# Attention scores in the graph stage, a float32 product for the linear part, and the adjacency stored in pieces

### What does this kernel compute?

```python
attn = jnp.einsum('bnhd,bmhd->bnmh', q, k) * scale          # q, k, v: projections of x
attn = attn.at[b_idx, loc_src, loc_dst].add(edge_attr @ We + be)
attn = jax.nn.softmax(attn, axis=2)
out = jnp.einsum('bnmh,bmhd->bnhd', attn, v).reshape(n_total, hid) @ Wo + bo
...
context = jnp.einsum('bhnd,bhne->bhde', k, v)                # the linear part
out = jnp.einsum('bhnd,bhde->bhne', q, context) / denom
return out.transpose(0, 2, 1, 3).reshape(b, n, h * d) @ w_out.T + b_out
...
summed = jax.ops.segment_sum(x[src], dst, num_segments=x.shape[0])   # the second layer
```

### What was edited?

The scores of the attention are made in the graph stage: its queries and keys are loaded there, TensorE makes them between the groups, ScalarE scales and evicts them, and they are stored in HBM. The attention stage loads them, and GpSimd adds them to the bias table, from which VectorE takes the maximum. The linear part's product is done in float32, without splits, on queries and a matrix stored once; both output biases enter it as a product with a row of ones instead of an addition by GpSimd. The one-hot rows that VectorE made for every fourth group are made by ScalarE like the others. The adjacency is stored in 16 pieces in the attention stage instead of at once at the end of the graph stage.

```diff
@@ build_graph
-    PIECES = (2, 4, 6, 8)
+    MIXED = (1, 2, 3, 4)
+    SCORED = (7, 8)
...
-        Mh, Ml = (ph.sb(n, [P, PAIRS, D], F32R) for n in ("Mh", "Ml"))
-        mqh, mql = (ph.sb(n, [P, DC, BLK], F32R) for n in ("mqh", "mql"))
+        M = ph.sb("M", [P, PAIRS, D])
+        mq, q, k = (ph.sb(n, [P, 2, DC, BLK]) for n in ("mq", "q", "k"))
...
+            def store_scores(t):
+                sp.wait_ge(S.s_ready, 2 * t + 2 + BASE)
+                sp.dma_start(G.s_dram[:, t * D:(t + 1) * D], score[:, :]).then_inc(S.s_out, 16)
...
-            through(sp, NG - 1)
-            sp.wait_ge(S.adj_added, NG + BASE)
-            sp.dma_start(G.adj_dram, adj[:, :]).then_inc(G.adj_out, 16)
-            store_mix(NT - 1)
-            sp.wait_ge(S.weights_in, 16 * W.loads + BASE)
+            store_scores(NT - 1)
+            sp.wait_ge(S.weights_in, 16 * 2 + BASE)
             sp.wait_ge(S.mix_out, 16 * NT + BASE)
+            sp.wait_ge(S.s_out, 16 * NT + BASE)
...
@@ ScalarE
-                if g % 4:
-                    act.activation(row16[:, g % RING], far[:, g % 2], ACT.Relu, scale=-1.0, bias=1.0
-                                   ).then_inc(S.row16_act, 1)
+                act.activation(row16[:, g % RING], far[:, g % 2], ACT.Relu, scale=-1.0, bias=1.0
+                               ).then_inc(S.row16_ready, 1)
...
-                if g % STEP == PIECES[-1] + 1:
+                if g % STEP == MIXED[-1] + 1:
...
+                if g % STEP == SCORED[-1] + 1:
+                    act.wait_ge(S.s_done, t + 1 + BASE)
+                    act.wait_ge(S.s_out, 16 * t + BASE)
+                    for r in range(2):
+                        act.activation(score[:, :].rearrange("p (m h r) -> p r h m", m=GRAPH, r=2)[:, r],
+                                       psM[r][:, 0:4 * GRAPH].rearrange("p (h m) -> p h m", h=4), ACT.Copy,
+                                       scale=DH ** -0.5).then_inc(S.s_ready, 1)
@@ VectorE
-                    if g % 4 == 0:
-                        dve.tensor_scalar(row16[:, n, i], number16[:, 0:P], rec[:, u, c + i, 8:9], None,
-                                          ALU.is_equal).then_inc(S.row16_dve, 1)
@@ TensorE, between the groups
-                    if t >= 2:
-                        pe.wait_ge(S.mix_ready, t - 1 + BASE)
-                n = slice(j * P, (j + 1) * P)
-                for i, (a, m) in enumerate(((mqh, Mh), (mqh, Ml), (mql, Mh))):
-                    mm = pe.matmul(psM[j][:, :], a[:, c, n], m[:, c], start=(c + i == 0), stop=(c == DC - 1 and i == 2))
+                    if t:
+                        pe.wait_ge(S.s_ready, 2 * t + BASE)
+                    pe.matmul(psM[0][:, :], G.ones[0:1, :], W.bsum[0:1, :], start=True, stop=False)
+                mm = pe.matmul(psM[0][:, :], mq[:, b % 2, c, j * P:(j + 1) * P], M[:, c], start=False, stop=(c == DC - 1))
...
+            def scored(t, r):
+                b, j = t // 2, t % 2
+                if r == 0:
+                    pe.wait_ge(S.mix_ready, t + 1 + BASE)
+                rows = slice(r * DH, (r + 1) * DH)
+                for h in range(4):
+                    for i in range(2):
+                        n = slice(j * P + i * GRAPH, j * P + (i + 1) * GRAPH)
+                        mm = pe.matmul(psM[r][i * GRAPH:(i + 1) * GRAPH, h * GRAPH:(h + 1) * GRAPH],
+                                       q[rows, b % 2, h, n], k[rows, b % 2, h, n], start=True, stop=True)
...
@@ graph_attention: SyncE, GpSimd, VectorE; TensorE's scores(t) is gone
+            for t in range(NT):
+                n = slice(t * D, (t + 1) * D)
...
+                sp.dma_start(score[:, t % 2], G.s_dram[:, n]).then_inc(score_in[t % 2], 16)
...
+                sp.dma_start(mix[:, t % 2], G.mix_dram[:, n]).then_inc(mix_in[t % 2], 16)
...
+                sp.dma_start(G.adj_dram[:, t * PIECE:(t + 1) * PIECE], G.adj[:, t * PIECE:(t + 1) * PIECE]
+                             ).then_inc(S.adj_out, 16)
...
-                pool.tensor_tensor(G.X[:, t], G.X[:, t], W.bsum[:, :], ALU.add).then_inc(S.x_summed, 1)
...
+                pool.tensor_tensor(a, a, score[:, t % 2], ALU.add).then_inc(S.score_added, 1)
...
-                    dve.scalar_tensor_tensor(out=heads[:, r], in0=psS[:, r, 0:4 * GRAPH].rearrange(
-                        "p (h m) -> p h m", h=4), scalar=DH ** -0.5, in1=bias[:, r], op0=ALU.mult,
-                        op1=ALU.add).then_inc(S.s_biased, 1)
@@ attention_projections
-                for s in range(max(0, 3 * b - 5), min(3 * b - 2, N_DEN)):
-                    sp.wait_ge(S.q_lo, s + 1 + BASE)
-                    n, c = s // DC, s % DC
-                    for dst, part in ((G.qh_dram, qh), (G.ql_dram, ql)):
-                        sp.dma_start(dst.rearrange("p (k c n) -> p k c n", c=DC, n=BLK)[:, 2 * n:2 * n + 2, c],
-                                     part[:, s % 2].bitcast(F32).rearrange("p (k n) -> p k n", k=2)
-                                     ).then_inc(q_out[s % 2], 16)
+                for g in [g for g in range(N_TOK // D) if (g * DC + DC - 1) // 3 + 1 == b]:
+                    sp.wait_ge(S.d_used, g * DC + DC + BASE)
+                    for k in (2 * g, 2 * g + 1):
+                        sp.dma_start(G.q_dram[:, k * DC * BLK:(k + 1) * DC * BLK].rearrange("p (c n) -> p c n", c=DC),
+                                     G.Q[:, :, k * BLK:(k + 1) * BLK]).then_inc(S.q_out, 16)
...
-            def split_q(s):
-                act.wait_ge(S.d_used, s + 1 + BASE)
-                if s >= 2:
-                    act.wait_ge(q_out[s % 2], 32 * (s // 2) + BASE)
-                act.activation(qh[:, s % 2], G.Q[:, s % DC, s // DC * D:(s // DC + 1) * D], ACT.Copy
-                               ).then_inc(S.q_hi, 1)
```

More of the change, by code:

```diff
@@ L641, in __init__, with load_values @@
         self.bo, self.bsum = (sb(n, [P, D]) for n in ("bo", "bsum"))
-        self.q, self.k = ([sb(n, [P, DC, BLK])] for n in ("q0", "k0"))
         self.v = [sb("v0", [P, 2, HEADS, VW])]
[L644 to L651, removed]
-                      G.av_dram[:, b * 2 * HEADS * VW:(b + 1) * 2 * HEADS * VW]).then_inc(sem, 16)
[L654 to L659, removed]
+    def load_values(self, eng, G, b, sem):
+        eng.dma_start(self.v[b % 2][:, :, :, :].rearrange("p j h d -> p (j h d)"),
+                      G.av_dram[:, b * 2 * HEADS * VW:(b + 1) * 2 * HEADS * VW]).then_inc(sem, 16)
 def build_graph(nc, G, w, W):
@@ L692, in build_graph @@
         names = ("rec_in0 rec_in1 bias_zero adj_zero numbered hot_ready bucket_ready far_ready row_ready "
-                 "row16_dve row16_act cols_ready bias_ready g_done adj_added sums_out bias_added weights_in "
-                 "m_in mq_in mix_done mix_ready mix_out").split()
+                 "row16_ready cols_ready bias_ready g_done adj_added sums_out bias_added weights_in "
+                 "b_in bsum_ready m_in q_in0 q_in1 mix_done mix_ready mix_out s_done s_ready s_out").split()
         S = type("Sems", (), dict(zip(names, ph.sems(*names))))
-        rec_in = (S.rec_in0, S.rec_in1)
+        rec_in, q_in = (S.rec_in0, S.rec_in1), (S.q_in0, S.q_in1)
         block = ph.block()
@@ L727, in load_queries @@
             def load_queries(b):
-                if b:
-                    sp.wait_ge(S.mix_done, 2 * b + BASE)
+                if b >= 2:
+                    sp.wait_ge(S.s_done, 2 * (b - 1) + BASE)
                 n = slice(b * DC * BLK, (b + 1) * DC * BLK)
-                for dst, source in ((mqh, G.qh_dram), (mql, G.ql_dram)):
-                    sp.dma_start(dst[:, :, :].bitcast(F32).rearrange("p c n -> p (c n)"), source[:, n]
-                                 ).then_inc(S.mq_in, 16)
+                for dst, source in ((mq, G.q_dram), (q, G.aq_dram), (k, G.ak_dram)):
+                    sp.dma_start(dst[:, b % 2].rearrange("p c n -> p (c n)"), source[:, n]).then_inc(q_in[b % 2], 16)
             def store_mix(t):
@@ L737, in store_mix @@
                 sp.dma_start(G.mix_dram[:, t * D:(t + 1) * D], mix[:, :]).then_inc(S.mix_out, 16)
+            def store_scores(t):
+                sp.wait_ge(S.s_ready, 2 * t + 2 + BASE)
+                sp.dma_start(G.s_dram[:, t * D:(t + 1) * D], score[:, :]).then_inc(S.s_out, 16)
             for m in range(2):
                 load(m)
-            for dst, source in ((Mh, G.mh_dram), (Ml, G.ml_dram)):
-                sp.dma_start(dst[:, :, :].bitcast(F32).rearrange("p c n -> p (c n)"), source).then_inc(S.m_in, 16)
+            for dst, name in ((W.bo, "bo"), (W.bsum, "b_out")):
+                sp.dma_start(dst[:, :], w[name].partition_broadcast(P)).then_inc(S.b_in, 16)
+            sp.dma_start(M[:, :, :].rearrange("p c n -> p (c n)"), G.m_dram).then_inc(S.m_in, 16)
             load_queries(0)
-            W.load(sp, G, w, S.weights_in)
+            load_queries(1)
+            W.load_values(sp, G, 0, S.weights_in)
+            sp.dma_start(W.wo[:, :, :], w["Wo"].rearrange("(c p) n -> p c n", p=P)).then_inc(S.weights_in, 16)
```

(184 more changed lines are left out.)

12 lines of the change are left out of this document (3 added, 9 removed).

### What did one profiled run look like?

How to read it: one execution, slowest core, us unless ns; L and a number is a source line. 1 busy time by engine, 2 the same in 40 slices (tenths; PEclk the granted TensorE clock), 3 DMA queues, 4 the chain that set the end, 5 groups by cost and what they waited for, 6 DMA issues and landing times. The chain is left out here.

```text
span 2722.3 us, 42477 instructions
## 1 busy us (share of the span) xinstructions
PE 2262.4 (83%) x14219; PEld 1874.2 (69%) x14219; DVE 1642.8 (60%) x2876; ACT 1132.9 (42%) x2452; POOL 1004.6 (37%) x1124
## 2 busy tenths in 40 slices
PE   5698886877749848999999949899898887797885
PEld 4697775555538627999999838688796576586771
DVE  6544556999967634666666557566212485545775
ACT  3211213999953315666666512111222221424650
POOL 0676775666643212332222232000000064304655
PEclk9899988999988978999999979899799888898995
DMA  7211555211134232414225133110210110213646
GB/s 241 81 52 36 202 168 194 79 52 55 48 153 150 87 120 63 154 58 150 82 84 204 51 133 100 48 52 23 82 32 1 39 47 16 101 32 108 193 139 193
DMA packets 114204, 265.76 MB, mean 98 GB/s; under 512 B 37176, under 2 KB 46136, under 8 KB 111104
## 3 DMA queue, kind: packets, MB, share of 16 engines
q1 hardware_dynamic: 76544, 171.09, 18.3%
q0 software_dynamic: 37232, 90.62, 10.9%
q10 hardware_dynamic: 272, 2.10, 0.2%
HBM read 253.30 MB, written 89.06 MB: 126 GB/s over the span
## 5 line engine op out<-in xcount | busy, mean ns | idle before, releaser
L2934 POOL DMA_INDIRECT rec_dram<-rec,rec_place x256 | 272.4, 1064 | 86.7 <-issue 80.4
L1978 PE MATMUL expertsA__psH<-expertsA__xh,expertsA__w1h 128*128 128x256 f32 x736 | 208.2, 283 | 9.5 <-DVE expertsA__w1l L1918 7.1
L1978 PE MATMUL expertsA__psH<-expertsA__xl,expertsA__w1h 128*128 128x256 f32 x736 | 207.2, 282 | 0.0
L1978 PE MATMUL expertsA__psH<-expertsA__xh,expertsA__w1l 128*128 128x256 f32 x736 | 207.2, 281 | 0.0
L881 PE MATMUL graph_psA<-graph_cols,graph_row 128*128 128x512 f16 x384 | 118.0, 389 | 87.2 <-DVE graph_cols L836 68.3
L836 DVE TENSOR_SCALAR graph_cols<-graph_number,graph_rec 128x512 f16<-128x512 f16 x384 | 161.6, 451 | 0.0
L1990 PE MATMUL expertsA__psY<-expertsA__w2h,expertsA__hh 128*128 128x512 f32 x368 | 147.9, 402 | 5.9 <-issue 5.9
L1978 PEld LDWEIGHTS expertsA__psH<-expertsA__xh,expertsA__w1h 128*128 128x128 f32 x736 | 139.7, 190 | 11.1 <-issue 7.3
L1990 PE MATMUL expertsA__psY<-expertsA__w2h,expertsA__hl 128*128 128x512 f32 x368 | 146.0, 397 | 0.0
L1990 PE MATMUL expertsA__psY<-expertsA__w2l,expertsA__hh 128*128 128x512 f32 x368 | 145.9, 396 | 0.0
L770 POOL TENSOR_TENSOR graph_bias<-graph_hot,graph_rec 128x256 f32<-128x256 f16 x192 | 123.3, 643 | 60.6 <-DVE graph_hot L832 60.6
(11 more groups left out here) (658 smaller groups left out, 7183.3 us busy)
## 6 DMA issues: line engine op xcount, KB each, us to landing
ys_dram<-expertsA__y SPq DMA_DIRECT2D x23, 512.0 KB, 2.8
ys_dram<-expertsB__y SPq DMA_DIRECT2D x23, 512.0 KB, 2.9
nmean_adj<-adj_dram SPq DMA_DIRECT2D x16, 512.0 KB, 3.6
av_dram<-aproj_av SPq DMA_DIRECT2D x8, 528.0 KB, 3.1
attn_v<-av_dram SPq DMA_DIRECT2D x8, 528.0 KB, 5.6
sort_owner<-key_dram SPq DMA_DIRECT2D x2, 2048.0 KB, 17.6
X<-in_x SPq DMA_DIRECT2D x1, 4096.0 KB, 33.3
rec_dram<-rec,rec_place POOLq DMA_INDIRECT x256
```

The costliest lines, as they stand in the source:

```text
L1978: mm = pe.matmul(psH[(u * FC + f) % RING][:, 0:BLK], a[:, c, n], b[:, c], start=(c + k == 0), stop=(c == DC - 1 and k == 2))
L2934: pool.indirect_dma_start(out=G.rec_dram, out_offset=bass.IndirectOffsetOnAxis(ap=G.rec_place[:, j:j + 1], axis=0), in_=G.rec[:, j], in_of ...
```

### How long did it take before?

| | |
|---|---|
| time, median of 3 runs | 2725.0 us (2722.73 to 2725.15) |
| profiled execution | 2724.32 us, span 2722.3 us |
| mean granted TensorE clock | 0.917 |
| busy, share of the span | PE 83%, DVE 60%, ACT 42%, POOL 37% |
| projections | about 272 to 463 us |
| graph | about 463 to 813 us, its last group done at 789 us |
| attention | about 813 to 936 us |

### What was predicted before the run?

Four successive stretches, each with its own limit: GpSimd's scatter in projections, ScalarE in graph, the adjacency store at its end, TensorE in attention. 2725 - 15 + 8 - 20 - 5 = 2693 us, range 2674 to 2711.

### Did it help?

Change in run time: -0.43%.

The changed kernel takes 2714.85 us (2708.93 to 2717.41), the kernel before in the same comparison 2725.59 us: a ratio of 0.9957, 95% interval 0.9946 to 0.9969. That is 10.7 us faster, where 32 were forecast, and above the forecast range of 2674 to 2711 us.

What follows compares the result with a forecast made beforehand.

Steps and rivals of the forecast that it cites:

- Attention: Attention stage, bound by TensorE: its scores go, but the first tile waits for a load and GpSimd's addition; 5 us less.
- The adjacency in pieces: End of the graph stage: with the adjacency stored later only small stores remain before the next work; 20 us less.
- Removing the scores from TensorE: Attention stage: TensorE's 11.3 us of scores go, but they filled its wait for the transposes' eviction; within the 5 us less.
- Projections: Stretch until about 463 us: ScalarE's splits and their wait for stores go, GpSimd's scatter stays; 15 us less.
- Graph stage: Graph loop: VectorE is relieved, ScalarE gets 20 and 13 us more work and becomes the limit; about 8 us longer.
- The rival named ahead: Graph loop: TensorE's float32 bursts and ScalarE's longer turn add up, 77 us instead of 8, 2762 us; chance of slower 0.04.

### Why was the prediction wrong?

The main cause: the change moved the adjacency, in 16 pieces, into the attention stage, and each piece stands in SyncE's queue directly in front of the next tile's score load. That load cannot be issued ahead of time, as a load of the linear part that waits for GpSimd stands in front of both. So nearly every tile pays a full round trip of issue, landing and addition, with the piece in it. It takes both, the piece and the late issue. With the score loads issued one tile earlier and all pieces left in, the attention stage took 128.1 instead of 153.6 us, and the kernel 2687.04 instead of 2714.85 us. With the order of the loads kept and the pieces taken out, the stage took 125.7 us; before the change it was 129.7.

- **Attention, the step that failed.** The prediction took 5 us off this stage: TensorE's score products go, and only "the first tile" waits for a load and GpSimd's addition. It put the pieces that move into this stage at nothing. The stage grew by 23.9 us, which is 28.9 us of error in one term. All 16 score additions waited for their loads, 98.2 us in total. What counts is that VectorE then waited for the additions: behind the first one 14 times, 33.7 us. With the score loads issued earlier it waited for none behind the first. Without the pieces GpSimd still waited for 15 loads, but VectorE, behind the first addition, only 7 times, 6.0 us. The prediction priced the engines' work and not the order in which SyncE may issue; two buffers were in the code, but the load of the next scores could not be issued before GpSimd's addition of the linear part. The Trainium skill says in "DMA: Bandwidth & Descriptors", section "Anatomy of one DMA — SWDGE (gpsimd) path", that DMA engines wait for no semaphore, since the wait is on the issuing sequencer before dispatch. The trace agrees, here for loads that SyncE issues: GpSimd's addition ended at 864.18 us, the load that waited for it left at 864.21, a piece at 864.58, and the score load, whose own buffer had long been free, at 865.05.
- **The adjacency in pieces.** At the border, the gap between the graph and the attention stage, the prediction counted 20 us less, and it was 19.7. With the adjacency stored whole again the gap was back at 26.4 us, the attention stage took 125.7 us, and the kernel 2711.69 us. So the pieces lose 27.9 us in attention, more than the 20.0 they gain. With each piece moved behind its tile's score load, bytes unchanged, the stage took 133.9 us and the kernel 2696.34. So 19.7 of the 27.9 us come from the pieces' place directly in front of the score loads; where the other 8.2 come from is not shown.
- **Removing the scores from TensorE.** Forecast as most of the 5 us. With the pieces out of the stage it comes to 4.0 us: from TensorE's first transposes to its last it took 102.7 us against 109.1 before, while the first ones began 7.6 us into the stage against 5.2, because the first scores are now loaded and added first. So this part of the term was of about the right size. With the score loads issued earlier and the pieces left in, the stage was only 1.6 us shorter than before.
- **Projections.** Forecast 15 us less, measured 16.2. The wait of ScalarE for its stores is gone, and GpSimd's scatter, which ends at 442.5 us, is now the limit, as was said.
- **Graph stage.** Forecast 8 us more, measured 5.0; in three runs with the same loop and only the transfers in another order it was 2.6 to 5.1. ScalarE did become the busiest engine, 301.3 of 316 us, but VectorE is level with it at 300.0, so that ScalarE alone as the limit is not shown and the near match is partly luck. The prediction added ScalarE's new instructions to its busy time by their listed lengths, 20 and 13 us. These came out at 19.8 and 17.5 us (an eviction of scores took 659 ns, not 416), but the busy time rose by 14.0 us only, since listed lengths overlap: ScalarE's groups before add up to 326 us where it was busy 287.2. VectorE lost a group listed with 50.0 us and became 12.7 us less busy, for the same reason and because its one-hot columns grew from 451 to 500 ns in the mean. Why they grew was not tried.
- **The rival named ahead**, TensorE's float32 bursts adding to ScalarE's turn in the graph loop at 77 us, did not happen; 5.0 us is all that stage lost. The slowdown came from a stretch for which no rival had been named.

The three terms outside attention sum to -30.9 us where -27 was forecast. What put the time outside the range is the attention term.

### What carries over to other kernels?

When a change replaces an operand made on chip by a load, follow that load through the queue of the engine that issues it: which wait stands in front, what releases that wait, and whether that release depends on the load before it. If it does, the buffers do not prefetch, and the cost of a tile is at least issue plus landing plus the consumer's work. Compare that with the work of the busiest engine in a tile: without the stores the round trip took 13.2 us for two tiles and cost little; with a store of 512 KB in each turn it took 18.4 and cost 27.9 us in the stage. So whoever moves a store to another stage asks which loads will stand behind it. Issue the load whose buffer comes free first ahead of the one that waits longer, and put stores that nobody needs soon behind both; the Trainium skill's rule in "DMA: Bandwidth & Descriptors", section "Rules for kernel authors", to issue a DMA early and wait for it late, was worth 27.8 us here. Nor can the listed lengths of an engine's instructions be added to its busy time before one has seen whether they overlap.

### What did the runs show of the hardware?

In the stalled attention stage TensorE's granted clock fell at times: from 840 to 860 us it was 0.74, a mean of its two levels of 1.2 and 2.4 GHz, with TensorE busy 15.96 of 20 us; in the 20 us before it was 0.91 with 15.45 us busy, in the 20 us behind 1.00 with 16.91. With the earlier score loads it was 1.00 from 840 to 860 us with 18.70 us busy, and before the change 1.00 with 20.00.

VectorE's maximum over the strided bias table, 128x512 values in steps of eight, took 1.08 to 1.22 us, where the same reduction over a contiguous tile had a mean of 0.686 us before. The Trainium skill says in "SBUF — State Buffer", section "Door 1: The DMA port swizzle", that an access which crosses into another 16-byte line pays a penalty, so that float32 can be stepped freely by up to four; the trace agrees, with 0.4 to 0.5 us more for steps of eight, though no run changed the step alone.
